# A 32-place ring for gathered rows in all four gather passes of a four-layer graph network, with table loads moved to the head of a group

### Which function is being tuned?

```python
xl = x @ Wl + bl; xr = x @ Wr + br              # layer 0, twice
xj = xl[src]                                    # gather by source
e = leaky_relu(xj + xr[dst], 0.2)
logits = e @ att
m = segment_max(logits, dst, num_segments=n)
ex = exp(logits - m[dst])
denom = segment_sum(ex, dst, num_segments=n)
out = segment_sum((ex / (denom[dst] + EPS))[:, None] * xj, dst, num_segments=n) + bias
...                                             # layer 1: sums by source, no maximum
score = leaky(logit[dst] + logit_src[src] + b1) # layer 2: a scalar score, then gated update
...
s = einsum('ehd,hd->eh', leaky_relu(h_src[src] + h_dst[dst], 0.2), attn)   # layer 3: 8 heads
x = layernorm(x + layer(x))                     # behind each layer
```

### What does the change do?

The ring has 32 places and serves E0, E1, E2 and E3. GpSimd's bound on overwriting a place lies 7 chunks back instead of 3. In E3 the gather goes to the ring, and SyncE copies to `rows` as in the other passes. On SyncE the tables of group `n+1` and the index columns of group `n+2` are issued ahead of the first copy of group `n`, in all four passes. The small tables that shared memory with the ring get places of their own, and the one-hot rows of the four slots lie at partitions 0, 32, 64 and 96.

```diff
+    RING = 2 * G
+    LAG = RING // CH - 1
...
-        starts = oh_e_flat[:, 0:NG * NCH + NCH - 1]
+        starts = oh_e_flat[:, 0:NG * NCH + LAG]
...
         def sp_edges(e, L):          # was sp_staged, for E0 to E2 alone
             w = On(e, anchor)
+            ring = tile_rows(L)
             def tables(it, lag):
                 u, i = it.slot(lag), it.number() - lag
                 w.hold_ge(L.acc.at(it, G - 1, lag=U + lag))
                 w.hold_ge(L.tab.at(it, lag=U + lag))
                 sem = L.tab.sem(it, lag)
                 e.dma_start(edge_sb[:, u, :], ...).then_inc(sem, 16)
-                e.dma_start(oh_rows[0:3, u, :], ...).then_inc(sem, 16)
+                e.dma_start(oh_rows[32 * u:32 * u + 3, :], ...).then_inc(sem, 16)
...
+                for hd in range(L.heads):
+                    e.dma_start(step_sb[hd * G:(hd + 1) * G, u, 0:L.SW], ...).then_inc(sem, 16)
...
             def turn(it):
                 u = it.slot()
                 w.hold_ge(L.tab.at(it))
...
+                if it.runs(-1, NG):
+                    tables(it, -1)
+                if it.runs(-2, NG):
+                    columns(it, -2)
                 for c in range(NCH):
                     w.hold_ge(L.block.at(it, c, lag=U))
                     w.hold_ge((sem0, (even[c] & 0x7fff) + base0))
                     w.hold_ge((sem1, (odd[c] & 0x7fff) + base1))
                     for g in range(c * CH, (c + 1) * CH):
                         e.dma_start(rows[:, u, g, 0:L.width], ring[:, bass.ds(place[g], 1), :]...).then_inc(L.gat[c].sem(it), 16)
-                    if c == 1:
-                        if it.runs(-1, NG):
-                            tables(it, -1)
-                        if it.runs(-2, NG):
-                            columns(it, -2)
...
         def pool_edges(e, L):        # was pool_staged
...
-                        e.indirect_dma_start(ring[:, g, :], None, L.src_rows,
+                        e.indirect_dma_start(ring[:, (it.n * G + g) % RING, :], None, L.src_rows,
...
-        def pool_edges(e, L):        # the direct gather of E3
-                for c in range(NCH):
-                    w.hold_ge(L.block.at(it, c, lag=U))
-                    for g in range(c * CH, (c + 1) * CH):
-                        w.hold_ge(L.side.at(it, g - LEAD) if g >= LEAD else L.side.at(it, g + G - LEAD, lag=1))
-                        e.indirect_dma_start(rows[:, u, g, 0:L.width], None, L.src_rows, ...
...
-        E3 = Edges(gather_c, 8, True, D4.saved())
+        E3 = Edges(gather_c, 8, True, D4.saved(), fetched[3])
```

More of the change, by code:

```diff
@@ L186, in build @@
     R1, R8 = RC + 2 * G + 1, RC + 8 * (3 * G + 1)
-    RS = R1 + G + 2 * NCH
+    RS, RS8 = R1 + G + 2 * NCH, R8 + G + 2 * NCH
     row_tab1 = dram("row_tab1", (NG, RS))
+    row_tab8 = dram("row_tab8", (NG, RS8))
     tile_tab = dram("tile_tab", (NG, P, TC), I32)
-    row_tab8 = dram("row_tab8", (NG, R8))
     gather_a = dram("gather_a", (NB * P, P))
@@ L210, in build @@
         ones = sb("ones", [P, P])
-        oh_w = sb("oh_w", [5, P], BF16)
+        oh_w = sb("oh_w", [P, P], BF16)
         minus_half = sb("minus_half", [P, NBB])
@@ L219, in build @@
         oh_e = sb("oh_e", [P, 8, P])
[L220 to L225, removed]
+        mixed_sb = sb("param", [P, 12 * P + 24 * P + 2 * CH * AW])
+        param = mixed_sb[:, 0:12 * P]
+        xw = mixed_sb[:, 36 * P:].rearrange("p (a b) -> p a b", a=2)
+        tile_rows = lambda L: mixed_sb[:, (4 if L.wide else 12) * P:][:, 0:RING * L.width].rearrange("p (t f) -> p t f", f=L.width)
+        assert RING * (P + 1) <= 24 * P + 2 * CH * AW
         tile_sb = sb("tile_sb", [P, 2 * U, TC], I32)
@@ L229, in build @@
         dump_row = sb("dump_row", [P, 1])
-        oh_rows = sb("oh_rows", [5, U, G * P], BF16)
+        oh_rows = sb("oh_rows", [P, G * P], BF16)
+        onehot_rows = lambda u, lo, n: oh_rows[32 * u:32 * u + 5, lo:lo + n]
+        onehot_w = lambda u: oh_w[32 * u:32 * u + 5, :]
         step_sb = sb("step_sb", [P, U, 3 * P + 2])
-        param = sb("param", [P, 12 * P])
+        row_sb = sb("row_sb", [1, U, RS8])
         att = sb("att", [P, P])
@@ L247, in build @@
         cin = sb("cin", [P, 5])
-        later = sb("later", [1, P])
-        later_row = sb("later_row", [1, P])
+        later, later_row = zeros[0:1, 0:P], zeros[0:1, P:2 * P]
         acc_tmp = sb("acc_tmp", [P, 2, AW])
@@ L322, in build @@
         FETCHED = 8 * NGT * CH * NCH
-        fetched.append([(sem, n + FETCHED) for sem, n in fetched[0]])
+        fetched += [[(sem, n + FETCHED) for sem, n in pair] for pair in fetched]
         tile_src = lambda c: masked[:, c % 2, :].bitcast(I32)
@@ L345, in build @@
         more = lambda k, n=G: spare(8 * P + k * G, n)[0:NG, :]
-        row8 = spare(3 * P, R8)[0:NG, :]
+        row8 = spare(3 * P, RS8)[0:NG, :]
         def tile_set(k):
@@ L364, in sp_prep @@
             e.dma_start(iota[:, :], a["c_iota"]).then_inc(consts_in, 16)
-            e.dma_start(oh_w[:, :], a["c_ohw"]).then_inc(consts_in, 16)
+            for u in range(U):
+                e.dma_start(onehot_w(u), a["c_ohw"]).then_inc(consts_in, 16)
             e.dma_start(oh_ws[:, :], a["c_ohs"]).then_inc(consts_in, 16)
@@ L431, in pool_prep @@
             w = On(e, anchor)
-            e.memset(oh_rows[:, :, :], 1.0).then_inc(ones_in_rows, 1)
+            e.memset(oh_rows[:, :], 1.0).then_inc(ones_in_rows, 1)
             w.wait_ge(first_tiles.at(0))
@@ L459, in pe_prep @@
             w = On(e, anchor)
-            e.wait_ge(consts_in, 16 * 6)
+            e.wait_ge(consts_in, 16 * (5 + U))
             for c in range(SC):
@@ L509, in dve_prep @@
             w.wait_ge(key_copied.at(SC - 1))
-            e.memset(starts[:, 0:NCH - 1], 1.0)
-            e.tensor_copy(starts[:, NCH - 1:], view(key, [(CH, NG * NCH)])).then_inc(starts_kept.sem, 1)
+            e.memset(starts[:, 0:LAG], 1.0)
+            e.tensor_scalar(starts[:, LAG:], view(key, [(CH, NG * NCH)]), 1.0, None, ALU.max).then_inc(starts_kept.sem, 1)
             for c in range(SC):
@@ L567, in dve_prep_rows @@
             w.wait_ge(own.so_far())
-            own.did(e.tensor_single_scalar(row1[:, R1:R1 + G].bitcast(I32), tile_i, G - 1, ALU.bitwise_and))
+            own.did(e.tensor_single_scalar(row1[:, R1:R1 + G].bitcast(I32), tile_i, RING - 1, ALU.bitwise_and))
             own.did(e.tensor_single_scalar(evens, view(tile_i[:, CH - 1:], [(CH, NCH)]), 3, ALU.arith_shift_right))
@@ L574, in dve_prep_rows @@
             w.wait_ge(own.so_far())
+            own.did(e.tensor_copy(row8[:, R8:RS8], row1[:, R1:RS]))
             own.did(e.tensor_copy(row8[:, 0:RC], row1[:, 0:RC]))
@@ L653, in build, with __init__ @@
         class Edges:
-            def __init__(self, src_rows, heads, vector, saved, staged=None):
+            def __init__(self, src_rows, heads, vector, saved, fetched):
                 self.src_rows, self.heads, self.vector, self.saved = src_rows, heads, vector, saved
@@ L662, in __init__ @@
                 self.SW = 3 * P + 2 if heads > 1 else 2 * P + 2
[L663 to L671, removed]
+                self.rw, self.at = (RS8, R8) if heads > 1 else (RS, R1)
+                self.fetched = fetched
+                self.cols = counts.landing("tile_columns_in", U, 1, NG)
+                self.gat = [counts.landing(name, 2, CH, NG) for name in ("residual_saved", "table_saved", "nodes_in", "step_rows_saved")]
                 self.row_tab = row_tab8 if heads > 1 else row_tab1
@@ L716, in same_bank_last, with offsets @@
             return 2 * [p for p in range(G // 2) if sum_bank(2 * p) is sum_bank(g)][-1] + 1
-        def offsets(e, engine, row, it, lag, at, unit):
+        def offsets(e, engine, it, lag, at, unit):
             _, v = nc.values_load_multi_w_load_instructions(
-                row[0:1, it.slot(lag), at:at + G].bitcast(I32), engines=[engine], min_val=0, max_val=(NB - 1) * unit,
+                row_sb[0:1, it.slot(lag), at:at + G].bitcast(I32), engines=[engine], min_val=0, max_val=(NB - 1) * unit,
                 skip_runtime_bounds_check_because="the blocks are clamped to NB - 1 where the table is made")
             return v
[L724 to L736, removed]
         def step_values(e, engine, ap, low, high):
@@ L742, in step_values, with sp_edges @@
             return v
-        def sp_staged(e, L):
+        def sp_edges(e, L):
             w = On(e, anchor)
-            ring = tile_rows(L.width)
+            ring = tile_rows(L)
             def tables(it, lag):
@@ L753, in tables @@
                 e.dma_start(edge_sb[:, u, :], edge_tab[bass.ds(i, 1), :, :].rearrange("o p k -> (o p) k")).then_inc(sem, 16)
-                e.dma_start(oh_rows[0:3, u, :], onehot_tab[:, bass.ds(i * (G * P), G * P)]).then_inc(sem, 16)
-                e.dma_start(L.row_ring[0:1, u, 0:L.rw], L.row_tab[bass.ds(i, 1), :]).then_inc(sem, 16)
-                e.dma_start(step_sb[0:G, u, 0:L.SW], step_tab[bass.ds(i * G, G), 0:L.SW]).then_inc(sem, 16)
```

(56 more changed lines are left out.)

### Where does the old version spend its time?

One profiled execution on the slowest core, in us unless ns is written; L12 is line 12 of the kernel. 1 busy time (PEld: TensorE's weight loads), 2 busy tenths in 40 slices (PEclk: granted clock), 3 DMA queues, 4 the chain that ended last, 5 costly groups with the idle time before them and its releaser, 6 DMA issues.

```text
span 13539.2 us, 299550 instructions
## 1 busy us (share of the span) xinstructions
PE 10816.1 (80%) x62330; PEld 8755.9 (65%) x62330; DVE 7923.5 (59%) x29141; ACT 5619.5 (42%) x14144; POOL 9132.0 (67%) x8305
## 2 busy tenths in 40 slices
PE   5777777767777778888888886788888888888886
PEld 4666666656666666666666665677777756666664
DVE  6666666656666665555555555333333368888887
ACT  1444444344444453333333335333333363333334
POOL 3666666456666667888888885666666527777775
PEclk7888888788888876667676767555555599898887
DMA  4333333343333333444444445344433322222222
GB/s 114 97 96 97 97 98 97 103 142 97 98 96 97 96 88 34 39 39 39 39 39 39 39 40 124 96 96 97 98 96 96 88 67 63 61 61 61 61 62 61
DMA packets 1579256, 1065.44 MB, mean 79 GB/s; under 512 B 398605, under 2 KB 1465734, under 8 KB 1578206
## 3 DMA queue, kind: packets, MB, share of 16 engines
q0 software_dynamic: 444224, 531.11, 23.1%
q1 hardware_dynamic: 1133982, 524.88, 14.4%
HBM read 533.77 MB, written 193.21 MB: 54 GB/s over the span
## 4 chain that ended last, share of the span: by engine, by line
PE 36%; DMA 15%; issue 10%; SPq 7%; DVE 5%; POOL 4%; ACT 2%; DVEq 1%; POOLq 0%; ACTq 0%
DMA scatter_s<-dst_side 11%; PE bank L876 10%; PE bank L863 5%; PE bank L860 5%; PE bank L861 4%; SPq L778 3%; SPq L739 3%; PE bank L844 2%; POOL scatter_s L1303 2%; PE bank L885 2%; PE bank L1336 2%; DMA rows<-tile_rows 2%; POOL tile_rows L810 2%; PE bank L1342 1%; DMA tile_rows<-gather_b,tile_sb 1%
## 5 line engine op out<-in xcount | busy, mean ns | idle before, releaser
L1303 POOL DMA_INDIRECT scatter_s<-dst_side x1664 | 2566.9, 1543 | 552.2 <-DMA scatter_s<-dst_side 275.5
L963 ACT ACTIVATE oh_e<-bank,weight,minus_w 128x128 f32<-128x128 f32 x4992 | 1876.2, 456 | 1520.9 <-PE bank L885 1395.4
L1075 DVE SCALAR_TENSOR_TENSOR agg<-agg,rescale,bank 128x130 f32 x4992 | 1680.1, 337 | 959.1 <-PE bank L876 714.4
L861 PE MATMUL bank<-rows,ident 128*128 128x128 f32 x9984 | 2182.8, 305 | 0.0
L810 POOL DMA_INDIRECT tile_rows<-gather_b,tile_sb x1568 | 1547.7, 987 | 910.5 <-issue 416.8
L810 POOL DMA_INDIRECT tile_rows<-gather_a,tile_sb x1568 | 1551.0, 989 | 786.2 <-issue 417.7
L810 POOL DMA_INDIRECT tile_rows<-gather_s,tile_sb x1568 | 1479.5, 944 | 838.7 <-issue 408.2
L860 PE MATMUL bank<-dst_side,oh_t 128*128 x4992 | 1291.0, 349 | 943.1 <-DMA rows<-tile_rows 800.4
L826 POOL DMA_INDIRECT rows<-gather_c,edge_sb x1664 | 1632.6, 981 | 598.4 <-issue 379.3
L876 PE MATMUL bank<-rows,oh_e 128*128 128x130 f32 x9984 | 1920.3, 350 | 31.3 <-ACT oh_e L963 16.3
L876 PEld LDWEIGHTS bank<-rows,oh_e 128*128 128x128 f32 x9984 | 1656.2, 250 | 258.1 <-issue 234.6
(11 more groups left out here) (361 smaller groups left out, 19179.6 us busy)
## 6 DMA issues: line engine op xcount, KB each, us to landing
rows<-tile_rows SPq DMA_DIRECT2D x3328, 64.0 KB
rows<-tile_rows SPq DMA_DIRECT2D x1664, 64.5 KB
scatter_s<-dst_side POOLq DMA_INDIRECT x1664, 3.4
rows<-gather_c,edge_sb POOLq DMA_INDIRECT x1664
rows<-scatter_s SPq DMA_DIRECT2D x56, 455.0 KB
tile_rows<-gather_a,tile_sb POOLq DMA_INDIRECT x1568
tile_rows<-gather_b,tile_sb POOLq DMA_INDIRECT x1568
tile_rows<-gather_s,tile_sb POOLq DMA_INDIRECT x1568
```

Source lines behind the costliest of these rows:

```text
L861: e.matmul(o, ident[:, :], rows[:, it.slot(), g, 0:P], start=False, stop=True).then_inc(L.side.sem, 1)
L963: e.activation(oh_e[:, g % 8, :], bank[7][:, (g % CH) * P:(g % CH + 1) * P], ACT.Relu, bias=weight[:, it.slot(2, 2), g:g + 1], scale=minus ...
L1075: e.scalar_tensor_tensor(old, old, rescale[:, it.slot(2, 2), g:g + 1], sum_bank(g)[:, (g % 2) * AW:(g % 2) * AW + L.aw], ALU.mult, ALU.add ...
L1303: e.indirect_dma_start(scatter_s[k], bass.IndirectOffsetOnAxis(ap=S_.target[:, it.slot(1), g:g + 1], axis=0), S_.summed[:, g % 8, :], None ...
```

### How long did it take before?

| what | value |
|---|---|
| time, median of 3 runs (range) | 13537.5 us (13535.46 to 13543.71) |
| profiled execution: time, span | 13541.07 us, 13539.2 us |
| busy: PE, DVE, ACT, POOL | 80%, 59%, 42%, 67% |
| granted TensorE clock, mean | 0.754 |
| PE waits at L860 for the copied rows, all passes | 878.0 us in 235 waits |
| from 3723 to 4062 us (E1): PE, DVE, POOL busy of 339 us | 269.74, 214.02, 227.56 us |
| from 9139 to 9477 us (E2): the same, of 338 us | 301.60, 121.96, 217.74 us |
| from 11847 to 12185 us (E3): the same, of 338 us | 275.41, 279.51, 249.46 us |

### What was expected?

The prediction took a serial chain from VectorE's last sum through tables and copies to TensorE's turn as the bound: 13,537 + 1,870 (E0 to E2) + 1,350 (E3) gives about 16,750 us, between 15,700 and 17,500.

### Faster or slower?

New time over old: 1.2211, so slower.

The changed kernel takes 16,528.59 us (median of 8 runs, 16,504.82 to 16,585.08), beside 13,544.13 us for the kernel before (8 runs). The ratio is 1.2211, with a 95% interval of 1.2197 to 1.2226: slower by 2,984 us. The profiled execution has a span of 16,527.8 us.

What follows compares the result with a forecast made beforehand.

Steps and rivals of the forecast that it cites:

- one mechanism: Serial chain in all four passes: first copy waits for VectorE's last sum of group n-3, TensorE for that copy; about 16,750 us.
- The gap in E1: TensorE's pause before opening a group in E1: claimed to grow from 5.0 to 11.7 us.
- E0 to E2, forecast 1,870 us: Passes E0, E1 and E2: each of 312 groups costs about 6 us more, 1,870 us.
- E3, forecast 1,350 us: Pass E3: VectorE's pause from last sum to next slope step grows 13 us to some 16, times 104 groups.
- the expected gain of the ring: E0, E1 and E2: GpSimd runs ahead, so about half a microsecond of ring waits per group comes back.
- The way to the other side: Sums of group n-3 end early, ring removes most of 878 us of waits: about 12,800 us; chance of faster 0.06.

### Why was the prediction right?

The forecast was 16,750 us, slower, by one mechanism; measured are 16,528.6 us, beside 13,544.1 us for the kernel before. The mechanism is the one shown: a group's first copy stands behind a late wait, and TensorE behind the copy. The forecast added 3,220 us for it, and the kernel lost 2,984.

**The main cause.** Tables of the next group may be loaded only when VectorE has ended its last sum of the group three back, whose slot they take. The change put that wait ahead of a group's first copy on SyncE, which issues in order, so copies that didn't need the wait stood behind it, and TensorE stood behind the copies. In E0 and E1 alone TensorE's waits for copied rows rose from 878.0 to 2,203.9 us. With nothing but the order put back the kernel took 13,728.8 us, 2,800 us less. With the order kept and the wait turned to an earlier event it took 14,069.9 us, 2,459 us less. With both it took 13,586.2 us, 0.24% above the kernel before, which took 13,551.3 us beside it. And the order alone, put into the kernel before, made that one 1,920 us slower, all of it in the three passes that it touched (1,923 us on TensorE).

**The gap in E1,** TensorE's pause before it opens a group. Forecast from rows of the kernel before: 3.3 us to the end of the last sum, 3.4 us of tables and columns, 2.8 us of copies, 2.0 us to land, 0.2 us of signals, 11.7 us in all. In the trace after: 3.38 us, 0.31 us to the first table, 3.84 us to the first copy, 1.94 us to the last of four copies, 1.83 us to land, 0.36 us to the matmul, 11.66 us. Single terms were off by up to 0.9 us and the errors cancelled, so that the sum hit within 0.1 us is luck; that it came near is not.

**E0 to E2, forecast 1,870 us, measured 1,721.** The forecast took 6 us a group for all three passes from one gap of E1. Measured are 6.0, 5.7 and 4.8 us. E2 is the mis-sized term, and its gap is not the reason. Before, TensorE waited in E2 64.5 us for copied rows, 0.6 us a group, and after 841.5 us, 8.1 a group: the wait grew by 7.5 us, more than 6. But its waits ahead of the matmuls that make the one-hot rows fell by 1.4 us a group (221.8 to 79.9 us over the pass), and its busy time by another 1.4 (2,036.6 to 1,892.7 us). The forecast had no row of E2 to read this from. With the order alone, and the tables at their old places, TensorE was busy for 2,040.7 us in E2, and with the order put back and the new places for 1,898.5, so the busy time goes with the new places and not with the order; why was not shown.

**E3, forecast 1,350 us, measured 1,225.** VectorE's pause between its last sum and its next slope step went from 2.4 to 15.9 us, where about 16 were forecast: 5.3 us of tables, 5.5 of columns, copies and landing, 5 by estimate for TensorE's first chunk and ScalarE's step. In the row after they are 5.7, 5.7 and 4.5 us. The pause grew by 13.5 us, but a group by 11.8, so the rest of VectorE's turn got shorter by 1.7 us. The forecast had priced the whole pause; where the 1.7 us came from was not shown.

**Where the expected gain of the ring went.** The larger ring did take SyncE's waits for gathers away, from 345 us over three passes (123.3, 111.3 and 110.9) to about 20. With the old order put back those passes were only 83 us shorter than before: 21, 26 and 36 us, 0.3 us a group. Under the changed order the ring and the new places of the tables were together worth some 200 us, 0.65 us a group where the forecast had half a microsecond, against 1,923 us that the order cost on 16 places.

**The way to the other side,** that the last sum would be long done when SyncE came to it, fell: SyncE waited for it 263 times for 1,614 us in E0 to E2 and 88 times for 1,043 us in E3. Even without it 12,800 us was out of reach: with the order put back the ring saved 83 us and not most of the 878.

The Trainium skill, in "Trainium Architecture — The Big Picture", section "Inside one NeuronCore", says that each engine has its own instruction stream and that engines synchronize only through semaphores. This trace agrees: SyncE's first table went out 0.31 us after the sum that it waited for, and no copy passed it. "DMA: Bandwidth & Descriptors", section "Rules for kernel authors", of the same skill says "Issue the DMA early, do compute, wait on its semaphore late". Here the tables stood earlier in the queue and the copies behind them landed later: TensorE's gap in E1 was 5.03 us in the row read before and 11.66 us after. Early in the program is not early in time when the queue has to wait first.

Left open: which of the tables' new places or other parts of the change makes S1 and its neighbours some 40 us longer. Between E1's last block sum and E2's first side sum are 3,476 us before and 3,481 with the order alone, and 3,496 to 3,523 us in the five kernels that have the new places; no run took a single one of those parts.

### What carries over to other kernels?

A wait on a queue that issues in order is a wait for everything behind it, so loads for the next group belong behind the transfers that the current one can't start without, or on an event that is over by then. Before moving such a load forward, find the time at which its wait ends in the trace, and lay the chain from there to the first consumer: issue, landing, first use. And wait for the last reader of a buffer, not for the end of the stage that read it: here the last reader was some 7 us earlier, and waiting for it took back 2,459 of the 2,984 us. To compare passes, mark their ends on the engine that ends them: an engine that runs further ahead ends its own part earlier without the pass being shorter.

### What did the runs show of the hardware that was not expected?

In S1, whose code kept its order of work, TensorE's mean granted clock was 0.70 in a stretch of 1,000 us before and 0.64 in one after. A clock of 0.70 or 0.64 is a mean of the two levels, 1.2 and 2.4 GHz; the records of both stretches alternate between them. From E1's last block sum to E2's first side sum it was 0.70 before and with the order alone on 16 places, and 0.63 to 0.65 in each of the five kernels with the tables' new places. The two lines are from the view by stretches (PE, PEld, DVE, ACT, POOL busy us and instructions, granted clock, DMA share, GB/s), before:

```profile
7000.00:8000.00 1000.00, 836.75 (x3805) 624.21 (x3804) 515.99 (x2987) 355.21 (x849) 834.76 (x542) 0.70 0.45 39
```

and after:

```profile
7500.00:8500.00 1000.00, 857.50 (x3760) 652.62 (x3759) 508.66 (x2944) 352.97 (x839) 831.82 (x541) 0.64 0.45 39
```

The same work at the lower clock takes PE 857.5 of 1,000 us where it took 836.75, for 45 instructions fewer. It goes with the kernels that have the tables' new places; that it comes from them was not shown.
